# Start of a two-layer transformer kernel: order of the first transfers, roots by ScalarE, class scores in another bank, fillers on TensorE

**Profile.** One profiled execution on the slowest core, in us unless ns is written; L12 is line 12 of the kernel. 1 busy time (PEld: TensorE's weight loads), 2 busy tenths in 40 slices (PEclk: granted clock), 3 DMA queues, 4 the chain that ended last, 5 costly groups with the idle time before them and its releaser, 6 DMA issues.

```text
span 214.3 us, 3556 instructions; the slowest of 8 cores (208.5 to 214.3 us)
## 1 busy us (share of the span) xinstructions
PE 202.3 (94%) x1295; PEld 130.1 (61%) x1295; DVE 150.8 (70%) x374; ACT 123.0 (57%) x192; POOL 43.1 (20%) x53
## 2 busy tenths in 40 slices
PE   8679999989999999999999999999999899889994
PEld 8546868665666665656755655655648876543333
DVE  1736695559889888798798796685638687784604
ACT  2023665539779779779788788693610270553370
POOL 8020202202422422332242243233010000000000
PEclk9965999999999999999999999999999999999999
DMA  5798029302303713112523033010000000000000
GB/s 120 121 337 302 4 98 349 98 0 102 92 6 101 254 40 102 29 69 89 223 85 101 0 98 102 0 50 3 0 0 0 0 3 0 0 0 3 0 0 24
DMA packets 7204, 16.10 MB, mean 75 GB/s; under 512 B 899, under 2 KB 1924, under 8 KB 6676
## 3 DMA queue, kind: packets, MB, share of 16 engines
q1 hardware_dynamic: 6724, 15.28, 21.8%
q10 hardware_dynamic: 464, 0.61, 1.7%
HBM read 15.72 MB, written 0.16 MB: 74 GB/s over the span
## 4 chain that ended last, share of the span: by engine, by line
PE 88%; DVE 6%; issue 3%; DMA 2%; ACT 0%; DVEq 0%
PE ps L1068 21%; PE ps L1044 8%; PE ps L1046 7%; PE ps L1045 7%; PE ps L1135 3%; PE ps L1294 3%; PE ps L1331 3%; PE ps L1346 3%; PE ps L1171 2%; PE ps L1063 2%; PE ps L1156 2%; PE ps L1296 2%; DMA x_in<-in_x 2%; PE ps L1132 2%; PE ps L1065 2%
## 5 line engine op out<-in xcount | busy, mean ns | idle before, releaser
L475 ACT ACTIVATE hid_f<-ps,cols 128x512 f32<-128x512 f32 x64 | 42.2, 678 | 31.5 <-PE ps L1046 31.4
L1068 PE MATMUL ps<-hid_f,w_f 128*128 128x512 f32 x98 | 51.4, 610 | 0.6 <-issue 0.5
L1044 PE MATMUL ps<-xh_t,w_l 128*128 128x512 f32 x64 | 39.9, 623 | 0.0
L410 POOL TENSOR_TENSOR w_l<-w_f,w_h 128x512 fp32r<-128x512 f32 x16 | 20.4, 1276 | 66.7 <-ACT w_h L430 66.7
L464 ACT ACT_TABLE_LOAD x26 | 33.4, 1283 | 0.5
L423 POOL TENSOR_TENSOR acc<-acc,prod 128x512 f32<-128x512 f32 x14 | 17.8, 1270 | 46.1 <-DVE prod L679 46.1
L1046 PE MATMUL ps<-xl_t,w_h 128*128 128x512 f32 x64 | 25.8, 403 | 0.0
L1045 PE MATMUL ps<-xh_t,w_h 128*128 128x512 f32 x64 | 25.7, 402 | 0.0
L1068 PEld LDWEIGHTS ps<-hid_f,w_f 128*128 128x128 f32 x98 | 17.0, 188 | 5.6 <-issue 2.5
L932 DVE TENSOR_REDUCE mx<-ps 128x1 f32<-128x512 f32 (+1 forms) x24 | 15.9, 687 | 6.2 <-PE ps L1296 5.9
L1044 PEld LDWEIGHTS ps<-xh_t,w_l 128*128 128x128 f32 x64 | 12.3, 193 | 10.3 <-issue 8.8
(11 more groups left out here) (248 smaller groups left out, 335.1 us busy)
## 6 DMA issues: line engine op xcount, KB each, us to landing
w_f<-in_w SPq DMA_DIRECT2D x32, 256.0 KB, 2.9
gate_b<-gates_scratch SPq DMA_DIRECT2D x4, 1024.0 KB, 8.1
cb<-in_c_b SPq DMA_DIRECT2D x1, 744.0 KB, 10.1
wts<-in_wts SPq DMA_DIRECT2D x1, 672.0 KB
turns<-in_c_rope SPq DMA_DIRECT2D x1, 512.0 KB, 10.4
x_in<-in_x SPq DMA_DIRECT2D x1, 256.0 KB, 3.9
wt_loc<-in_wt_loc ACTq DMA_DIRECT2D x1, 256.0 KB, 5.6
wt_cls<-in_wt_cls SPq DMA_DIRECT2D x1, 256.0 KB, 9.9
```

Source lines behind the costliest of these rows:

```text
L410: g.tensor_tensor(w1_l[:, e % 2, :], w1_f[:, e % WBUF, :], w1_h[:, e % 2, :].bitcast(F32), ALU.subtract).then_inc(w1_ready, 1)
L475: ins = nc.scalar.activation(hid_f[:, u % RING, :], bank(H_BANK + u % 2), ACT.Gelu, bias=b1[:, u:u + 1])
L1044: mm(dst, w1_l[:, s % 2, fs], xh_t[:, :], start=True, stop=False)
L1068: mm(bank(Y_BANK), w2_f[:, s % WBUF, f * P:(f + 1) * P], hid_f[:, u % RING, :], start=f == 0, stop=f == FC - 1).then_inc(chunk_done, 1)
```

**Timings so far.**

- time, median of 3 runs: 217.01 us (215.83 to 217.1)
- the profiled execution: 216.07 us, span 214.3 us (core 1, the slowest shown)
- spans of the 8 cores: 208.5 us (core 3), the others 212.2 to 214.3 us
- busy: TensorE, VectorE, ScalarE, GpSimd: 94%, 70%, 57%, 20%
- granted TensorE clock, mean: 0.973 to 0.982, core 3 0.991

**Reference program.**

```python
# x: (4, 512, 128)
xn = layernorm(x)                                   # (x - mean) / sqrt(var + 1e-5)
x = x + concat(class_attention(xn), windowed_attention(xn)) \
      + moe(xn)      # 16 experts of 512, top 4 by -|xn-key|^2 + xn@rw + rb; exact gelu
xn = layernorm(x)
x = x + causal_attention(xn)                        # 16 heads of 8, 4 key heads, rotary
      + ternary_ffn(xn)                             # relu, width 512
```

**Change tried.** Transfers: SyncE issues the small router bias right behind the columns, `w1` of the first expert and the class weights after it, and then waits for these two to land, one by one, before it issues the local weights and their bias (until now issued by ScalarE) and the rest; the rotary constants go behind the gates. Layer norms: ScalarE computes the root, and VectorE a reciprocal and one Newton step, in place of a guess by bits and three Newton steps. ScalarE copies the transposed input before it rounds the first weights. The class scores are written to bank 7 (`MISC`) in place of bank 4, so the projections need no longer wait for the class exponential; the gates' transposes do. TensorE gets four filler products ahead of the transposes and two behind the products of constants, and ten in place of sixteen in the second norm. The first window's scores follow the next hidden chunk rather than precede it.

```diff
-KEEP_UP = 16
+KEEP_UP = 10
@@ SyncE
-            weights(0)
             sp.dma_start(rb[:, :], t["rb"].rearrange("(a n) -> a n", a=1)).then_inc(rout_arrived, 16)
+            weights_1(0)
             sp.dma_start(wt_cls[:, :], t["wt_cls"]).then_inc(wcls_arrived, 16)
-            weights(1)
+
+            sp.wait_ge(w1_arrived[0], 16)
+            sp.dma_start(wt_loc[:, :], t["wt_loc"]).then_inc(wloc_arrived, 16)
+            sp.dma_start(bias_loc[:, :], t["b_loc"].rearrange("(a n) -> a n", a=1).broadcast_to([P, 3 * P])
+                         ).then_inc(wloc_arrived, 16)
+            sp.wait_ge(wcls_arrived, 16)
+            weights_1(1)
+            weights_2(0)
             sp.dma_start(wts1[:, :], t["wts1"]).then_inc(wts1_arrived, 16)
             sp.dma_start(b2_1[:, :], t["b2_1"].rearrange("(a n) -> a n", a=1)).then_inc(wts1_arrived, 16)
+            weights_2(1)
+            weights_1(2)
             sp.dma_start(cb16[:, :].bitcast(U16), t["c_b16"]).then_inc(cb16_arrived, 16)
-            weights(2)
-            sp.dma_start(turns[:, :], t["c_rope"]).then_inc(rope_arrived, 16)
+            weights_2(2)
...
             gates(0)
             gates(1)
+            sp.dma_start(turns[:, :], t["c_rope"]).then_inc(rope_arrived, 16)
@@ ScalarE
             act.dma_start(cf32[:, :], t["c_f32"]).then_inc(cf32_arrived, 16)
-            act.dma_start(wt_loc[:, :], t["wt_loc"]).then_inc(wloc_arrived, 16)
-            act.dma_start(bias_loc[:, :], t["b_loc"].rearrange("(a n) -> a n", a=1).broadcast_to([P, 3 * P])
-                          ).then_inc(wloc_arrived, 16)
...
+            def square_root(round_):
+                bring_table(ACT.Sqrt)
+                act.wait_ge(var_ready, round_)
+                nc.scalar.activation(sd[:, :], ve[:, :], ACT.Sqrt).then_inc(root_done, 1)
+
+            square_root(1)
...
-            high_w1(0)
             act.wait_ge(xnT_full, 1)
             copy(xn_t[:, WIN:WIN + S], bank(MISC)).then_inc(xnT_done, 1)
+            high_w1(0)
...
-            bring_table(ACT.Exp)
             act.wait_ge(tern_ready, 2)
             copy(q1_r[:, :], q1[:, 0, :]).then_inc(q1_ready, 1)
+            square_root(2)
+            bring_table(ACT.Exp)
@@ VectorE
-            def inv_sqrt(y, var, tmp, seed):
-                link(v.tensor_scalar(seed, var.bitcast(I32), 1, None, ALU.logical_shift_right))
-                link(v.tensor_scalar(seed, seed, -1.0, float(MAGIC), ALU.mult, ALU.add))
-                for n in range(3):
-                    y0 = seed.bitcast(F32) if n == 0 else y
-                    link(v.tensor_tensor(tmp, y0, y0, ALU.mult))
-                    link(v.scalar_tensor_tensor(out=tmp, in0=tmp, scalar=-0.5, in1=var, op0=ALU.mult, op1=ALU.mult))
-                    link(v.scalar_tensor_tensor(out=y, in0=tmp, scalar=1.5, in1=y0, op0=ALU.add, op1=ALU.mult))
+            def inv_sqrt(y, var, tmp, root, round_):
+                dve.wait_ge(root_done, round_)
+                link(v.reciprocal(y, root))
+                link(v.tensor_tensor(tmp, y, y, ALU.mult))
+                link(v.scalar_tensor_tensor(out=tmp, in0=tmp, scalar=-0.5, in1=var, op0=ALU.mult, op1=ALU.mult))
+                link(v.scalar_tensor_tensor(out=y, in0=tmp, scalar=1.5, in1=y, op0=ALU.add, op1=ALU.mult))
@@ TensorE
+            pe.wait_ge(var_ready, 1)
+            for i in range(4):
+                mm(bank(H_BANK)[:, 0:P], ones[:, :], ones[:, :], start=True, stop=True)
             pe.wait_ge(cf32_arrived, 16)
             for i in range(TT):
                 pe.wait_ge(xn_ready, i + 1)
...
+            for i in range(2):
+                mm(bank(H_BANK)[:, 0:P], ones[:, :], ones[:, :], start=True, stop=True)
             pe.wait_ge(wcls_arrived, 16)
...
-                mm(ps[0:32, S_BANK + 1, :], q_blk[:, :], kt_cls, start=True, stop=True).then_inc(sc_full, 1)
+                mm(ps[0:32, MISC, :], q_blk[:, :], kt_cls, start=True, stop=True).then_inc(sc_full, 1)
 
             def project():
 
                 pe.wait_ge(wloc_arrived, 32)
-
-                pe.wait_ge(cexp_done, 1)
...
                     pe.wait_ge(dense_ready, 1)
+                    pe.wait_ge(cexp_done, 1)
...
-                if 0 <= u + 1 < UNITS0:
+                if 0 < u + 1 < UNITS0:
                     scores(u + 1)
                 hidden(s, 2)
+                if u + 1 == 0:
+                    scores(0)
                 chore(CHORES.get((s, 1)))
```

More of the change, by code:

```diff
@@ L11 @@
 U16 = mybir.dt.uint16
-I32 = mybir.dt.int32
 U32 = mybir.dt.uint32
@@ L45 @@
 SCALE = 1.0 / math.sqrt(HD)
-MAGIC = 0x5F3759DF
 UNITS0 = 2 * NQ
@@ L158, in build @@
         ve, rstd, nt_a, xsq = (sb(n, [P, TT]) for n in ("ve", "rstd", "nt_a", "xsq"))
-        bits = sb("bits", [P, TT], I32)
+        sd = sb("sd", [P, TT])
         rout_g = sb("rout_g", [P, 2, E])
@@ L247, in build @@
         w2_arrived = [sem(f"w2_arrived{n}") for n in range(WBUF)]
-        (zeroed, nat_zeroed, dv, xn_ready, xnT_full, xnT_done, split_done, routg_ready, logits_full, gsub_ready, gexp_done,
+        (zeroed, nat_zeroed, dv, var_ready, root_done, xn_ready, xnT_full, xnT_done, split_done, routg_ready, logits_full, gsub_ready, gexp_done,
          dense_ready, gT_full, gT_done, qc_full, qblk_ready, kc_full, kc_done, sc_full, cmax_ready,
@@ L252, in build @@
          gam_full, tern_ready, q1_ready) = sems(
-            "zeroed nat_zeroed dv xn_ready xnT_full xnT_done split_done routg_ready logits_full gsub_ready gexp_done "
+            "zeroed nat_zeroed dv var_ready root_done xn_ready xnT_full xnT_done split_done routg_ready logits_full gsub_ready gexp_done "
             "dense_ready gT_full gT_done qc_full qblk_ready kc_full kc_done sc_full cmax_ready "
@@ L339, in _, with weights_1 @@
             sp.dma_start(cols[:, :], t["cols"]).then_inc(cols_arrived, 16)
-            def weights(e):
+            def weights_1(e):
                 if e >= WBUF:
@@ L345, in weights, with weights_2 @@
                 sp.dma_start(w1_f[:, e % WBUF, :], t["w1"][e]).then_inc(w1_arrived[e % WBUF], 16)
+            def weights_2(e):
                 if e >= WBUF:
@@ L371, in _ @@
             gates(1)
+            sp.dma_start(turns[:, :], t["c_rope"]).then_inc(rope_arrived, 16)
             for e in range(WBUF, E):
-                weights(e)
+                weights_1(e)
+                weights_2(e)
                 if e in (GATE_GROUP + 2, 2 * GATE_GROUP + 2):
@@ L466, in _, with high_w1 @@
             bring_table.count = 0
+            def square_root(round_):
[3 more added lines that the diff above has]
+            square_root(1)
+            def high_w1(e):
+                act.wait_ge(w1_arrived[e % WBUF], 16 * (e // WBUF + 1))
+                if e >= 2:
+                    act.wait_ge(h_full, (e - 1) * FC)
+                copy(w1_h[:, e % 2, :], w1_f[:, e % WBUF, :]).then_inc(w1_high, 1)
+            act.wait_ge(xnT_full, 1)
+            copy(xn_t[:, WIN:WIN + S], bank(MISC)).then_inc(xnT_done, 1)
+            high_w1(0)
+            act.wait_ge(kc_full, 1)
+            nc.scalar.activation(kt_cls, bank(S_BANK), ACT.Identity, bias=bias_cls[:, 1:2]).then_inc(kc_done, 1)
+            act.wait_ge(gsub_ready, 1)
+            nc.scalar.activation(gate[:, :, :], gate[:, :, :], ACT.Exp).then_inc(gexp_done, 1)
+            act.wait_ge(cmax_ready, 1)
+            nc.scalar.activation(p_cls, ps[0:32, MISC, :], ACT.Exp, bias=cstat[:, 0:1],
+                                 accum_out=cstat[:, 1:2]).then_inc(cexp_done, 1)
             bring_table(ACT.Gelu)
@@ L591, in link, with statistics @@
                 dve.wait_ge(dv, done[0])
-            def inv_sqrt(y, var, tmp, seed):
-                link(v.tensor_scalar(seed, var.bitcast(I32), 1, None, ALU.logical_shift_right))
-                link(v.tensor_scalar(seed, seed, -1.0, float(MAGIC), ALU.mult, ALU.add))
-                for n in range(3):
-                    y0 = seed.bitcast(F32) if n == 0 else y
-                    link(v.tensor_tensor(tmp, y0, y0, ALU.mult))
-                    link(v.scalar_tensor_tensor(out=tmp, in0=tmp, scalar=-0.5, in1=var, op0=ALU.mult, op1=ALU.mult))
-                    link(v.scalar_tensor_tensor(out=y, in0=tmp, scalar=1.5, in1=y0, op0=ALU.add, op1=ALU.mult))
-            def statistics():
+            def inv_sqrt(y, var, tmp, root, round_):
[4 more added lines that the diff above has]
+                link(v.scalar_tensor_tensor(out=y, in0=tmp, scalar=1.5, in1=y, op0=ALU.add, op1=ALU.mult))
+            def statistics(round_):
                 mean, var, tmp, total = mv[:, :, 0], mv[:, :, 1], nt_a[:, :], ve[:, :]
@@ L607, in statistics @@
                 link(ins)
-                link(v.tensor_scalar(total, var, EPS, None, ALU.add))
-                inv_sqrt(rstd[:, :], ve[:, :], nt_a[:, :], bits[:, :])
+                v.tensor_scalar(total, var, EPS, None, ALU.add).then_inc(var_ready, 1)
+                dve.wait_ge(var_ready, round_)
+                inv_sqrt(rstd[:, :], ve[:, :], nt_a[:, :], sd[:, :], round_)
```

(6 more changed lines are left out.)

**Predicted.** TensorE was taken to bound the kernel nearly throughout, busy 94% of the span. 214.3 - 7.0 - 0.7 - 1.05 = 205.5 us of span; with 1.8 us above the span and something for the slowest core, 208.5 us, range 206 to 213.

**Effect.** Change in run time: -3.0%.

| | before | after |
|---|---|---|
| undisturbed runs | 216.97 us (median of 4) | 210.45 and 210.46 us |
| ratio, 95% interval | | 0.9695 [0.9663, 0.9727] |
| the profiled execution: time, span | 216.07, 214.3 us | 210.45, 208.7 us |
| spans of the 8 cores | 208.5 to 214.3 us | 206.2 to 208.7 us |

What follows compares the result with a forecast made beforehand.

Steps and rivals of the forecast that it cites:

- The start: First stage up to the projections' end: closing TensorE's gap ends them near 18.4 us, 7.0 us ahead of core 1.
- one wait, for a small bias transfer: Core 1's first constant product starts at 12.31 us, operands ready near 9.6; the bias queued behind two 256 KB weights.
- The fillers: First stage: filling gaps helps bring every core to core 3's course; four extra products before the transposes cost about 0.9 us.
- The shorter root: Second layer norm: a ScalarE root and four steps replace eleven of 12 VectorE steps, minus 1.05 us.
- the course of core 3: First stage without the gap: clock 1.00, projections at 16.00 to 19.31 us, span 5.8 us shorter; every core should follow.
- The second norm: From variance to first normalized tile: fewer VectorE steps give minus 1.05 us; the ten remaining fillers end before that.
- The hidden chunk moved into the stacks' wait: At the stacks: one 0.7 us hidden chunk moves into the 1.06 us wait ahead of the scores, minus 0.7 us.
- The allowance for the slowest core: Whole kernel: an unspecified something for the slowest of eight cores, added with 1.8 us to the 205.5 us span.
- its way to slower: Chained queue waits and 512 KB ahead of later weights stall TensorE at first gated outputs: about 220 us; slower chance 0.03.

**Why the prediction was right, and where it fell short.**

**The main cause.** The kernel is 3.05% faster, 210.45 against 216.97 us, mainly because TensorE is no longer idle for long in its first 12 us and so keeps the full clock there. Before, seven of the eight cores lost it: core 1 ran from about 12 to 22 us at the lower of the two clock levels (1.2 instead of 2.4 GHz; granted clock 0.66 from 8.8 to 19.3 us and 0.76 from there to 25.6). After, it is 1.00 in both stretches on all cores, and the projections end at 18.15 us on core 0 instead of 25.43 on core 1. That idle time is the cause was shown by adding only idle-time fillers: with the new order of transfers alone the kernel took 215.43 us (ratio 0.9949); with twelve more warm-up products beside it, which compute nothing of use, 212.49 us (0.9832), at 1.00 on all cores. One end is open: in two of the runs a core fell to 0.84 though TensorE had waited at most 0.33 and 0.61 us ahead of its transposes.

**The start, forecast at minus 7.0 us: right in size** (18.15 against 25.43 us, minus 7.3), **wrong in which parts do it.** The forecast put the low clock down to one wait, for a small bias transfer, and the gain to moving that transfer forward and filling the gaps. The kernel before shows that this was too narrow: its core 0 did not wait for the bias at all and still ran at 0.59 from 8.8 to 19.3 us. TensorE had stood idle 1.59 us there ahead of the transposes, until VectorE had normalized the input, and then 0.44 us for the class weights:

```profile
8.71 1.01 PE L994 MATMUL ps<-cf,xn 128*128 128x128 f32 x4 [1.59 <-DVE xn L612]
```

- The order of transfers is needed: the full change with the old order took 215.56 us (0.9948). Its three cores that waited at most 0.69 us ahead of the products of constants ended at 206.6 to 206.7 us, the five that waited 2.09 to 3.12 us at 211.4 to 214.2.
- It isn't enough. Alone it brings the first weights so early that GpSimd's subtraction runs into the chain of VectorE steps that form the root, where one took 1.12 instead of 0.16 us on core 0; TensorE then stood idle 3.13 us ahead of the transposes and lost the clock there instead. The forecast had passed over the new order on ScalarE, the copy of the transposed input ahead of the rounding of the first weights, which puts that subtraction later: added to the transfers, it gave 212.94 us (0.9874).
- The fillers were credited and weren't needed: without the six of them the change took 209.15 us (0.9672, interval 0.9613 to 0.9731), though one core then fell to 0.84 in the start.
- The shorter root was counted for the second norm only. It shortens the first one as much: from the variance to the first normalized tile it is 1.32 us on core 0, against 2.39 on core 1 before. What that is worth by itself was not measured.

The size owes something to luck. The forecast took the course of core 3 of the kernel before, whose projections ended at 19.31 us. Less that core's wait of 1.01 us for the class exponential and plus 0.9 us for four filler products, this gives 19.2 us and not the 18.4 that the forecast named. The wait for the exponential is indeed gone:

```profile
16.00 1.97 PE L1027 MATMUL ps<-wt_loc,xn_t 128*128 128x256 f32 x8 [1.01 <-ACT prob L455]
...
14.92 1.89 PE L1044 MATMUL ps<-wt_loc,xn_t 128*128 128x256 f32 x8
```

The first line is core 3 before, the second core 0 after. The fillers do cost time: on core 0 the first product with the class weights starts at 10.26 us, without the fillers at 9.52. But on core 3 before it started at 10.26 us too, so something that the forecast left out paid for them. The shorter root in the first norm is the likely part; it isn't shown.

On the collision the Trainium skill, "SBUF — State Buffer", section "Who interferes with whom", says that a VectorE instruction with two inputs in SBUF contends with a GpSimd instruction that reads SBUF, and that the one issued later waits. The trace agrees: the step held up has two such inputs, began at 7.95 us, and ended at 9.07, just behind GpSimd's 9.05.

**The second norm, forecast at minus 1.05 us: right.** From the variance to the first normalized tile it went from 2.38 to 1.32 us, minus 1.06.

**The hidden chunk moved into the stacks' wait, forecast at minus 0.7 us: right where the weights come in time.** On core 5 the wait ahead of the first scores falls from the 1.06 us of core 1 before to 0.35, minus 0.71, as the chunk now stands in it. On core 0 it is 1.93 us.

```profile
37.55 0.39 PE L1150 MATMUL ps<-k_st,q_st 32*96 32x128 f32 x8 [0.35 <-issue]
```

**The allowance for the slowest core was the term that was mis-sized.** The sum gave 205.5 us of span, and some 1.2 us more for the slowest core; the slowest span was 208.7, that is 3.2 more. The time came out at 210.45 us, not 208.5. The larger part comes from late transfers, which the forecast had named only as its way to slower, with a stall at the first gated outputs. The stall came at the scores of the windowed attention: 512 KB of rotary constants, first read at 160.5 us on core 0, were put ahead of expert 3's first weights. ScalarE waited up to 3.09 us for these, TensorE up to 1.93 us behind it, and cores 0 and 3 fell to the low clock again (0.79 from 38 to 46 us on both). With the constants issued behind these weights, and nothing else changed, the kernel took 208.34 us (0.9621), its slowest core 206.5 us. So that wait explains 2.2 of the 3.2 us; where the other 1.0 comes from isn't shown.

**What to carry to other kernels.**

When a start-up stage runs at a low granted clock, look for each stretch in which TensorE is idle before it, and follow what ended every one: here a transfer held one and VectorE the other. The new order of transfers alone gave half a per cent, everything else without it half a per cent, and all together three. A transfer that comes sooner starts what waits for it sooner, so ask which engine that work will disturb. A transfer that nothing needs for 100 us belongs behind the next one that an engine in program order will wait for.

**What the runs showed of the hardware that was not expected.**

- A VectorE step on 128x4 elements took 1.12 us instead of 0.16 beside GpSimd's 128x512 subtraction. The other way round the subtraction took 1.82 us instead of 1.26, when it began together with VectorE's own subtraction of 128x512 tiles (the kernel before with the new transfers and ScalarE's copy first, core 1).
- On core 0 the transposes started 0.8 us later with the longer warm-up than with the transfers alone (11.18 against 10.38 us), and its span was 2.9 us shorter (210.4 against 213.3 us): what the clock gave back was more than the delay.
